# Row normalisations that follow two attentions move into the attentions' engine programs, and narrow score tiles are computed several heads at a time

### Which function is being tuned?

```python
x1 = x0 + gate * attention0(modulate(layernorm(x0)))     # causal, one key/value head shared by 16 query heads
h  = modulate(layernorm(x1))                             # tokens for the gate
logits = h @ wg                                          # top-1 of 8 experts, capacity 640
x2 = x1 + gate * experts(h, softmax(logits))
x3 = x2 + gate * attention1(modulate(layernorm(x2)))     # not causal, l2-normed q and k
h  = modulate(layernorm(x3))                             # input of the local part
out = x3 + gate * local_layers(h)                        # 2 layers of windowed attention and feed-forward
```

### Which lines change?

The functions `gate` and `local_input` and their blocks are gone. Their work is now a set of five functions (`gate_after`, `local_input_after`) that `attend` calls at the end of each engine's program, for steps `n = 0 .. 10`. The last batch's `normalise`, `out_project`, `invert_sums`, `output` and `residual` are placed between the first of those steps. The stream's tiles are aliases of tiles that attention holds, and the gate's tokens `htok` of `probs`. In attention 0, `b_tile` and `exp` now handle 1, 1, 2 and 4 heads at once for `k = 0, 1, 2, 3`, so that a unit has 11 such tiles where it had 16. At the start of each attention only unit 0's maxima are turned and moved ahead of the batches (unit 1's come during unit 0), and the stores of the first batch's parts are issued part by part.

```diff
+    g.probs = g.sb("probs", [P, CH, UH, N])
+    g.wg = g.sb("wg", [P, E])
+    g.route_c = g.sb("route_c", [P, P + 3 * E])
+    g.logits = g.sb("logits", [P, NT // P, E])
+    g.htok = g.probs[:, 0:2, :, :].rearrange("p k h (a c) -> p (k h a) c", c=C)
+    stream_tiles(g)
+    g.gs = {n: g.sem("g_" + n) for n in (
+        "setup", "x_loaded", "sq", "turned", "htok", "lpsum", "logits",
+        "vec", "counts", "zeroed", "scattered", "picked", "pturned", "pscaled", "x2", "x2_stored")}
...
-def allocate_stream(g):
-    g.sx = g.sb("s_x", [P, XS, N])
-    g.sxc = g.sb("s_xc", [P, 3, N])
-    g.ssq = g.sb("s_sq", [P, 2, N])
-    g.sh = g.sb("s_h", [P, 2, N])
+def stream_tiles(g):
+    g.sx = g.qk
+    g.sxc = [g.ra[:, 0, :], g.ra[:, 1, :], g.rb[:, 0, :]]
+    g.ssq = g.res
+    g.sh = g.l2spread[:, :, :].rearrange("p (s c) n -> p s (c n)", s=2)
 
 
...
+def gate_after(g, x):
+    s, base = g.gs, B
+    def sync(sp, n, finish):
+        if n == 0:
+            for it in range(XS):
+                stream_load(g, sp, base, it, x)
+        if n == 1:
+            sp.dma_start(g.wg[:, :], g.ins["wg"]).then_inc(s["setup"], 16)
+            sp.dma_start(g.route_c[:, :], g.ins["route_c"]).then_inc(s["setup"], 16)
+            for it in range(XS, B - 1):
+                stream_load(g, sp, base, it, x)
+            finish()
+            stream_load(g, sp, base, B - 1, x)
+            sp.dma_start(g.slots.rearrange("(p r) c -> p r c", p=P),
+                         g.zero_row[:, :].unsqueeze(1).broadcast_to([P, E * CAP // P, C])).then_inc(s["zeroed"], 16)
+            sp.wait_ge(s["zeroed"], 16)
+    def tensor(pe, n):
+        if n < B:
+            stream_mean(g, pe, base, n, 1)
+        if 1 <= n <= B:
+            stream_variance(g, pe, base, n - 1)
+        if 2 <= n <= B + 1:
+            stream_spread(g, pe, base, n - 2)
+        if n < 3:
+            return
+        it = n - 3
+        pe.wait_ge(g.ns["h"], base + it + 1)
+        if it:
+            pe.wait_ge(s["htok"], it)
+        else:
+            pe.wait_ge(g.as_["o_copied"], B * UNITS)
+            pe.wait_ge(s["setup"], 32)
+        for c in range(CH):
+            mm = pe.transpose(g.bank[5][:, c * P:(c + 1) * P], g.sh[:, it % 2, c * P:(c + 1) * P], g.ident[:, :])
+        mm.then_inc(s["turned"], 1)
+        if it:
+            pe.wait_ge(s["logits"], it)
+        for c in range(CH):
+            mm = pe.matmul(g.bank[6][:, c * E:(c + 1) * E], g.sh[:, it % 2, c * P:(c + 1) * P], g.wg[:, :],
+                           start=(c == 0), stop=True, skip_group_check=True)
+        mm.then_inc(s["lpsum"], 1)
+    def scalar(act, n):
+        if n < B:
+            stream_square(g, act, base, n)
+    def gpsimd(pool, n):
+        if n < B:
+            norm_power(g, pool, base + n)
+    def vector(dve, n):
+        if 2 <= n <= B + 1:
+            norm_repeat(g, dve, base + n - 2)
+        if n < B:
+            stream_center(g, dve, base, n)
+        if 1 <= n <= B:
+            stream_epsilon(g, dve, base, n - 1)
+        if 2 <= n <= B + 1:
+            stream_finish(g, dve, base, n - 2, n - 2, s["lpsum"], n - 3)
+        if n < 3:
+            return
+        it = n - 3
+        at = slice(it * CH, (it + 1) * CH)
+        if it == 0:
+            dve.wait_ge(g.as_["pv"], B * UNITS * CH)
+        dve.wait_ge(s["turned"], it + 1)
+        dve.tensor_copy(g.htok[:, at, :], g.bank[5][:, :].rearrange("p (c n) -> p c n", c=CH))\
+           .then_inc(s["htok"], 1)
+        dve.wait_ge(s["lpsum"], it + 1)
+        dve.tensor_copy(g.logits[:, at, :], g.bank[6][:, 0:CH * E].rearrange("p (c n) -> p c n", c=CH))\
+           .then_inc(s["logits"], 1)
+    return sync, tensor, scalar, gpsimd, vector
+def local_input_after(g, x, h_out):
+    stored, base = [g.sem("h_stored0"), g.sem("h_stored1")], 3 * B
+    def sync(sp, n, finish):
+        def store(it):
+            sp.wait_ge(g.ns["h"], base + it + 1)
+            sp.dma_start(h_out[it], g.sh[:, it % 2, :]).then_inc(stored[it % 2], 16)
+        if n == 0:
+            for it in range(XS):
+                stream_load(g, sp, base, it, x)
+        if n == 1:
+            for it in range(XS, B - 1):
+                stream_load(g, sp, base, it, x)
+            store(0)
+            finish()
+            stream_load(g, sp, base, B - 1, x)
+            for it in range(1, B):
+                store(it)
+            for half in stored:
+                sp.wait_ge(half, B // 2 * 16)
+    def tensor(pe, n):
+        if n < B:
+            stream_mean(g, pe, base, n, 4)
+        if 1 <= n <= B:
+            stream_variance(g, pe, base, n - 1)
+        if 2 <= n <= B + 1:
+            stream_spread(g, pe, base, n - 2)
+    def scalar(act, n):
+        if n < B:
+            stream_square(g, act, base, n)
+    def gpsimd(pool, n):
+        if n < B:
+            norm_power(g, pool, base + n)
+    def vector(dve, n):
+        if 2 <= n <= B + 1:
+            norm_repeat(g, dve, base + n - 2)
+        if n < B:
+            stream_center(g, dve, base, n)
+        if 1 <= n <= B:
+            stream_epsilon(g, dve, base, n - 1)
+        if 2 <= n <= B + 1:
+            stream_finish(g, dve, base, n - 2, n - 2 + B, stored[n % 2], (n - 2) // 2 * 16)
+    return sync, tensor, scalar, gpsimd, vector
+def attend(g, layer, x, x_out, after):
 
 
 
@@ -667,6 +811,13 @@
     hk = (lambda h: 0) if causal else (lambda h: h)
     qk = (lambda q: 0) if causal else (lambda q: q)
     PARTS_STORED = 2 * PARTS * 16
+    together = (1, 1, 2, 4) if causal else (1, 1, 1, 1)
+    first_of = [sum(UH // m for m in together[:k]) for k in range(CH + 1)]
+    b_per = first_of[CH]
+    def b_tiles(i, n):
+        return i * (UNITS * b_per) + (n if causal else n - B * (per - sum(UH // m for m in (1, 1, 2, 4))) * UNITS)
 
     def loaded(i, u):
 
@@ -674,9 +825,15 @@
         return it * (each * 16) + (each * 16 if causal or u % UNITS == 0 else each * 16 - B * 16)
 
     first_tensor, first_scalar, first_gpsimd, first_vector = project_first(g, layer, x)
+    after_sync, after_tensor, after_scalar, after_gpsimd, after_vector = after
+    STEPS = B + 3
 
     def first_query(k):
         return P * k if causal else 0
+    def b_scores(ring, k):
+        m = together[k]
+        return SB[ring % 3][:, 0:m * (N - first_query(k))].rearrange("p (h n) -> p h n", h=m)
 
     def query_chunk(j):
 
@@ -714,9 +871,8 @@
     def a_unit(q, last):
         return q + 2 if not (last and q >= 2) else None
 
-    def m_unit(q, first, last):
-
-        return q + 1 if not (first and q == 0) and not (last and q == UNITS - 1) else None
+    def m_unit(q, last):
+        return q + 1 if not (last and q == UNITS - 1) else None
 
...
+            for part in range(PARTS):
+                for w in range(2):
+                    store_part(lo, w, part)
             sp.wait_ge(ps["parts_stored"], (lo + 1) * 2 * PARTS * 16)
             for u in range(UNITS):
                 load(lo, 0, u)
             sp.wait_ge(ns["xc"], lo + B * layer + 1)
             load_x(lo)
-            for w in range(2):
-                store_parts(lo + 1, w)
-            for u in range(2):
-                move_max(lo, 0, u)
+            store_parts(lo + 1, 0)
+            move_max(lo, 0, 0)
+            store_parts(lo + 1, 1)
             batches(sp, batch)
+            def finish():
+                store(hi)
+                sp.wait_ge(s["x_stored"], hi * 16)
+            sp.wait_ge(s["x_stored"], (hi - 1) * 16)
+            after_sync(sp, 0, finish)
             keep(hi, -1)
             pack(hi)
-            store(hi)
-            sp.wait_ge(s["x_stored"], hi * 16)
+            after_sync(sp, 1, finish)
...
-                n = q * per + k * UH + h
-                ring = n % (UNITS * per)
-                t0 = first_query(k)
+                m = together[k]
+                ring = q * b_per + first_of[k] + h // m
                 if k + h == 0:
                     pe.wait_ge(s["m_loaded"], (i * 4 + q + 1) * 16)
                 if ring >= 3:
-                    pe.wait_ge(s["exp"], i * 64 + n - 2)
+                    pe.wait_ge(s["exp"], b_tiles(i, ring - 2))
                 elif ring == 0 and (not isinstance(i, int) or i):
-                    pe.wait_ge(s["exp"], i * 64)
-                pe.matmul(SB[ring % 3][:, t0:N], g.K[0:RM, slot, qk(q), hk(h), k * P:(k + 1) * P],
-                          g.Q[0:RM, slot, q, h, t0:N], start=True, stop=True).then_inc(s["b_scores"], 1)
+                    pe.wait_ge(s["exp"], b_tiles(i, 0))
+                pe.matmul(b_scores(ring, k), g.K[0:RM, slot, qk(q), hk(h), k * P:(k + 1) * P],
+                          g.Q[0:RM, slot, q, h:h + m, first_query(k):N], start=True, stop=True)\
+                  .then_inc(s["b_scores"], 1)
...
-                    u, m = a_unit(q, last), m_unit(q, first, last)
+                    u, m = a_unit(q, last), m_unit(q, last)
                     for k in range(CH):
                         for h in range(UH):
```

(132 more changed lines are left out.)

5 lines of the change are left out of this document (1 added, 4 removed).

### What does the profiler show before the change?

The page is one execution under the profiler, slowest core; times in us unless marked ns, Lnnn a source line. Parts: engine busy times, 40 slices in busy tenths (PEclk is TensorE's granted clock), DMA queues, the critical chain, the costliest instruction groups (busy, mean ns, idle before and its releaser), DMA issues. The chain is left out here.

```text
span 2206.3 us, 41497 instructions
## 1 busy us (share of the span) xinstructions
PE 1799.6 (82%) x13060; PEld 939.0 (43%) x13060; DVE 1409.2 (64%) x2467; ACT 1162.2 (53%) x2814; POOL 928.2 (42%) x1035
## 2 busy tenths in 40 slices
PE   4798888887167357999999996389999999999996
PEld 2344444435156223333333222245555555555552
DVE  5566667654211345776777782468888788888872
ACT  0265555560033014766666673067777677776771
POOL 3255455441411421122222111267667677666760
PEclk9599999896589557998999997699999999999996
DMA  2122222223133311222222222311111111111210
GB/s 70 50 83 87 79 82 86 78 75 102 52 93 87 112 54 51 87 86 77 76 87 90 86 75 78 115 33 30 44 37 34 37 38 50 41 39 41 53 42 17
DMA packets 98742, 145.42 MB, mean 66 GB/s; under 512 B 13528, under 2 KB 51611, under 8 KB 98456
## 3 DMA queue, kind: packets, MB, share of 16 engines
q1 hardware_dynamic: 96536, 139.33, 20.2%
q0 software_dynamic: 2048, 4.16, 0.7%
HBM read 78.74 MB, written 49.28 MB: 58 GB/s over the span
## 5 line engine op out<-in xcount | busy, mean ns | idle before, releaser
L1230 DVE TENSOR_REDUCE M_sb<-banks 128x1 f32<-128x512 f32 (+3 forms) x1024 | 549.0, 581 | 293.3 <-PE banks L831 147.8
L1026 ACT ACTIVATE probs_sb<-banks 128x512 f32<-128x512 f32 (+3 forms) x1024 | 473.4, 516 | 324.5 <-PE banks L866 319.2
L831 PE MATMUL banks<-K_sb,Q_sb 72*128 72x512 bf16 (+3 forms) x1024 | 375.7, 372 | 48.4 <-issue 20.8
L866 PE MATMUL banks<-Q_sb,K_sb 75*128 75x512 bf16 (+3 forms) x1024 | 359.8, 358 | 37.4 <-DMA Q_sb<-mrows_sb 31.2
L882 PE MATMUL banks<-probs_sb,V_sb 128*32 128x512 f32 (+3 forms) x2048 | 250.2, 555 | 6.4 <-POOL probs_sb L1119 5.2
L831 PEld LDWEIGHTS banks<-K_sb,Q_sb 72*128 72x128 bf16 x1024 | 105.1, 103 | 316.1 <-DVE M_sb L1230 164.8
L2201 ACT ACTIVATE l_p_sb<-banks,l_nb_sb,l_inv_sb 128x128 f32<-128x128 f32 x512 | 228.1, 465 | 10.7 <-DVE l_nb_sb L2373 9.9
L2287 POOL TENSOR_TENSOR l_pn_sb<-l_p_sb,l_rs_sb 128x512 f32<-128x512 f32 x128 | 150.1, 1172 | 144.2 <-DVE l_rs_sb L2379 142.7
L2279 POOL TENSOR_TENSOR l_inv_sb<-l_clip_sb,l_minus_half_sb 128x16 f32<-128x16 f32 x64 | 186.2, 2910 | 56.0 <-DVE l_clip_sb L2348 54.1
L2272 POOL TENSOR_TENSOR l_ts_sb<-l_t_sb 128x1024 f32<-128x1024 f32 x64 | 153.2, 2394 | 42.4 <-DVE l_t_sb L2327 25.6
L866 PEld LDWEIGHTS banks<-Q_sb,K_sb 75*128 75x128 bf16 x1024 | 102.9, 101 | 136.3 <-ACT probs_sb L1026 32.3
(11 more groups left out here) (258 smaller groups left out, 3426.1 us busy)
## 6 DMA issues: line engine op xcount, KB each, us to landing
Q_sb<-qk_dram SPq DMA_DIRECT2D x192, 96.0 KB
o_dram<-osum_sb SPq DMA_DIRECT2D x64, 256.0 KB, 2.6
l_vs_sb<-l_vt_sb SPq DMA_DIRECT2D x112, 128.0 KB, 2.3
qk_dram<-parts_sb SPq DMA_DIRECT2D x96, 128.0 KB
K_sb<-qk_dram SPq DMA_DIRECT2D x32, 288.0 KB
spack_sb<-o_dram SPq DMA_DIRECT2D x16, 256.0 KB, 3.6
opack_sb<-o_dram SPq DMA_DIRECT2D x16, 256.0 KB, 3.7
x<-xnew_sb SPq DMA_DIRECT2D x16, 256.0 KB, 5.5
```

The source lines that it names most:

```text
L831: mm = pe.matmul(out[:, 0:width], g.Q[0:RK, par, q, h, k * P:(k + 1) * P], g.K[0:RK, par, qk(q), hk(h), 0:width], start=True, stop=not causal)
L866: pe.matmul(SB[ring % 3][:, t0:N], g.K[0:RM, slot, qk(q), hk(h), k * P:(k + 1) * P], g.Q[0:RM, slot, q, h, t0:N], start=True, stop=True).t ...
L1026: act.activation(g.probs[:, k, h, t0:N], SB[ring % 3][:, t0:N], ACT.Exp, scale=scale)\
L1230: dve.reduce_max(g.M[:, u % 2, k, h:h + 1], SA[ring % 3][:, 0:width], AX.X, negate=True)\
```

### How long did it take before?

| what | value |
|---|---|
| time, median of 3 runs | 2208.63 us (2202.42 to 2208.76) |
| profiled execution's own time | 2208.01 us |
| its span | 2206.3 us |
| PE busy | 1799.6 us, 82% |
| VectorE busy | 1409.2 us, 64% |
| ScalarE busy | 1162.2 us, 53% |
| GpSimd busy | 928.2 us, 42% |
| VectorE, first step of gate's stream to its last logits | 515.63 to 557.96 us |
| VectorE, first step of local input's stream to its last tile | 1363.35 to 1394.42 us |

### What was expected?

The prediction took none of the three changed places to be bound by one engine's busy time. Hand-overs 32 + narrow tiles 8 + starts 6 = 46 us; 2208.6 - 46 = 2163 us, range 2143 to 2184 us.

### What happened to the run time?

Faster: a run takes 2.9% less time than it did.

| | before | changed |
|---|---|---|
| time, median | 2208.18 us (2202.42 to 2208.76, 4 runs) | 2143.99 us (2139.54 to 2151.03, 4 runs) |
| ratio, with its 95% interval | 1 | 0.9714 (0.9687 to 0.9741) |
| mean granted clock of PE in the profiled execution | 0.882 | 0.900 |
| tiles of second scores and exponentials | 1024 | 864 |

The change gained 64 us where 46 were forecast. The time lies at the lower end of the range of 2143 to 2184 us.

The account below looks back on a forecast made before the run.

Parts of the forecast that it names:

- the overlap: At both hand-overs, stream loads and first steps run beside the last output's round trip through memory: 32 us gained.
- the starts: At each attention's start, moving unit 0's maxima early and storing by part gain 3 us, 6 in all.
- 5 us given back: At the hand-overs, of 37.5 us: stream loads precede the last output's DMA transfers, and steps share VectorE and GpSimd.
- The merged tiles: In attention 0, fewer, wider exponentials save 25 us of ScalarE over 32 units; a third, 8 us, counts.
- The feared way to a slower kernel: Three-bank ring: PE's queue stands 600 ns per merged tile, losing 58 us, about 2229 us; slower by over 0.3%: 0.03.
- the steps after the fourth keep their pace: In the streams at the hand-overs, steps after the fourth run at the same pace as before; no gain counted.

### Why the gain was larger than forecast: the overlap was sized about right, the starts were three times too small

**The main cause: loads and first steps of the two streams now run beside the last output's round trip.** Before, the last batch's sums went to memory and back, the output was computed and stored, and only then were the stream's first tiles loaded and its pipeline filled: 19.0 and 18.5 us from VectorE's last output to the stream's fourth step. Now that step starts 0.7 us after the output starts. With the old order put back inside the joined programs, all else kept, the kernel took 2176.1 us in place of 2144 to 2146 us. By the ratios that is 34 us, give or take 8, about half of the 63 us gained, and 26 us by the traces. The forecast was 32 us, and its mechanism held. Its 5 us given back came to 4.4 us by the traces: with the old order 30.6 us more lay between the output and the fourth step, and the hand-overs got 26.2 us longer. The Trainium skill, "DMA: Bandwidth & Descriptors", section "Rules for kernel authors", tells authors to issue a DMA early and to wait on its semaphore late, so that its fixed cost overlaps. The trace agrees: the four loads are issued 20 us before the last output's store, and VectorE's first step on them starts 13 us before the last output.

**The joined programs as such are worth little.** Without the overlap but with the block's edge gone, the first stream step came 9.0 us after the last output's start at both hand-overs, against 10.0 and 9.5 us before: 1.5 us for the two.

**The step that failed: the starts.** The forecast gave 3 us to each attention. It looked at the two moves of maxima, and named storing part by part without a price of its own. Taking the starts back cost 20 us, and 18 to 19 us by the traces. Two things were missed. Storing the first batch's parts as each is ready, and not a tensor at a time when all of its parts are, was worth 12 us by the times and 10 by the traces: the first loads of attention 0 wait for all six stores, and were issued at 51.92 us where the old order had them at 57.18 us; each attention reached its first scores, those for the maxima, 5 us earlier. And unit 1's maxima had to be found, split and turned before any second scores, those for ScalarE, could begin. With unit 0's alone on the path, the second scores began 16.3 us after the first in attention 0 (20.6 before) and 28.0 us in attention 1 (32.3 before), another 8 us for the two.

**The merged tiles: the right size for a wrong count.** The forecast counted 25 us less of ScalarE from the mean durations of one exponential (276, 368 and 600 ns) and put a third of it, 8 us, on the path. ScalarE's busy time in attention 0 fell by 11.9 us, half of the count, because neighbouring exponentials overlap: three of 600 ns stand in the trace as one run of 1.52 us. The narrow ones gained most by that. In 28 units of the kernel before, 112 exponentials of 128 queries kept ScalarE busy for 25.6 us, 229 ns each, and 113 of 256 queries for 37.5 us, 332 ns each. In the changed kernel there were 85 more of 512 elements, which lasted 595 ns, and they added 50.0 us, 588 ns each: the merged ones hardly overlap. The tiles alone on the kernel before gained 6 us (1 to 11), of which the trace shows 4.7 us between the first and last store of sums. The remaining doubt is about their share in the changed kernel: taking them back there cost 18 us. The traces of the two kernels differ by 23.4 us. Of that, 8.3 us lie in attention 0, 4.5 us in the first hand-over and 11.2 us in attention 1, whose instructions were the same but whose granted clock was 0.92 in place of 0.95. The hand-over's share went with the tiles in all eight traces: the gate's stream from its fourth step to routing took 32.8 and 33.3 us at a clock of 0.81 in the two without merged tiles, and 28.7 to 29.3 us at 1.00 in the six with them. Whether this and the clock of attention 1 follow from the tiles or fell so by chance is open: there is one profiled execution of each kernel, two of the changed one, and that of the tiles taken back was the slowest of its four.

**The feared way to a slower kernel did not occur.** The forecast's strongest rival was that TensorE stands for 600 ns at each merged tile because the ring has three banks, which would have cost 58 us. The tiles alone made the kernel no slower, and in them TensorE waited 9.2 us for ScalarE ahead of the second scores in attention 0, 13.8 us before, at most 1.5 us at a time.

**The term left out: the clock at the hand-overs.** The forecast said that the steps after the fourth keep their pace, and its 19.0 and 18.5 us held three first steps at half clock. The table has both hand-overs in us, with the granted clock in brackets, for the kernel before, for the kernel before with the merged tiles alone, and for the changed kernel with the old order put back:

| | before | merged tiles alone | old order, joined programs |
|---|---|---|---|
| hand-over 1: last output to the stream's first step | 10.0 | 9.6 | 9.0 |
| hand-over 1: first step to fourth | 9.8 (0.50) | 6.9 (0.86) | 7.0 (0.85) |
| hand-over 1: fourth step to routing | 32.8 (0.81) | 28.7 (1.00) | 28.7 (1.00) |
| hand-over 2: last output to the stream's first step | 9.5 | 9.6 | 9.1 |
| hand-over 2: first step to fourth | 9.8 (0.52) | 9.8 (0.50) | 7.1 (0.83) |
| hand-over 2: fourth step to the first local weights | 24.1 (0.85) | 24.3 (0.85) | 22.6 (0.92) |

The first two columns have the same program and the same edges at the hand-overs, and still the first hand-over was 7.6 us shorter with the tiles alone. By the traces the two hand-overs gained 38.7 us. Putting the old order back gave up 26 of them and the edges are 1.5; the other 11 us lie in steps of the last column that have the same work as before and ran at a higher clock: 2.9 and 4.2 us at the first hand-over, 2.7 and 1.5 us at the second. Another 6 us lie in attention 1, at 0.95 in place of 0.93. The forecast put nothing on either. Why the clock was higher in one kernel than in another is not shown. The windows of 5 us in the first steps of the gate's stream, for the kernel before (PE busy first, granted clock third from the end):

```profile
515.00:520.00 5.00, 5.00 (x13) 2.78 (x12) 1.54 (x3) 1.26 (x2) 0.82 (x1) 0.50 0.39 110
520.00:525.00 5.00, 5.00 (x19) 3.97 (x19) 1.97 (x5) 0.63 (x1) 1.22 (x2) 0.50 0.21 55
```

The same gate program, run right behind attention 0, ended at half clock in one kernel and at full clock in another. The windows at its end, for the kernel before:

```profile
540.00:545.00 5.00, 5.00 (x42) 4.52 (x40) 4.01 (x9) 0.63 (x1) 1.16 (x2) 1.00 0.00 0
545.00:550.00 5.00, 4.73 (x29) 4.64 (x28) 3.08 (x8) 0.00 (x0) 1.01 (x1) 0.67 0.00 2
550.00:555.00 5.00, 4.38 (x22) 4.29 (x22) 2.36 (x5) 0.00 (x0) 0.00 (x0) 0.50 0.00 0
```

and for the kernel with the merged tiles alone:

```profile
527.00:532.00 5.00, 5.00 (x42) 4.52 (x41) 3.21 (x9) 1.10 (x2) 1.90 (x2) 1.00 0.00 0
532.00:537.00 5.00, 4.33 (x39) 4.15 (x37) 3.75 (x9) 0.00 (x0) 1.12 (x2) 1.00 0.02 5
537.00:542.00 5.00, 3.41 (x30) 3.35 (x30) 3.00 (x8) 0.00 (x0) 0.00 (x0) 1.00 0.00 0
```

At 0.50, which is 1.2 GHz, 22 matmuls get done in 5 us, at 1.00 about 30 to 40. The Trainium skill, "TensorE: Matmul & The Clock Gate", section "What's actually happening", states that the slow rate is the default and that activity releases it; the trace agrees as far as it goes, since in the kernel before the granted clock fell to 0.50 in the gap ahead of each stream and rose to 1.00 once the stream's matmuls ran. There it fell again to 0.50 at the end of the gate's stream, with TensorE busy for 4.38 of 5 us; the runs do not show why.

### What carries over to other kernels?

Where one stage ends with a long chain through memory for its last piece and the next stage starts with the first piece, put the two into the same engine programs and weave the steps: only the last piece has to wait. At a stage's start, list everything that the first unit waits for, in time order, and send each part when it is ready; the stores ahead of a first load are as much on that path as the operands. Savings of an engine are better taken from its busy time than from the mean duration of one instruction, since neighbours overlap. Compare the granted clock stage by stage before a difference between two traces is put down to the program.

### What did the runs show of the hardware that was not expected?

- One exponential of 128x512 lasts 600 ns and one of 128x128 lasts 276 ns, but 155 fewer of them freed only 11.9 us, 77 ns apiece, since an exponential begins before the one ahead of it has ended.
- The granted clock of a short stage differed between kernels in which its program is the same. The gate's last 13 us ran at 0.50 to 0.67 in the kernel before and at 1.00 in the one with the merged tiles alone, whose attention had ended 7.7 us earlier, and from its fourth step on the stream took 32.8 and 28.7 us. Its three first steps took 9.8 us at a clock of 0.50 and 6.9 us at 0.86.
- Executions of one kernel spread over 1%: the merged tiles alone ranged from 2191.45 us at a mean granted clock of 0.890 to 2214.32 us at 0.877. The profiled execution of that kernel was its fastest, 16.6 us below the profiled one of the kernel before (2191.45 and 2208.01 us), while the ratio of the two kernels is 0.9973, 6 us.
